# Two cross-attention layers, a ternary FFN and a mixture of experts: first maxima by four heads, halved ternaries, filler matmuls, and a last expert in column halves

### What does this kernel compute?

```python
x = x + tanh(g_xattn[0]) * cross_attention(layernorm(x), ctx)              # 100 queries, 722 keys, 16 heads of 32, D = 512
x = x + tanh(g_ffn[0])   * ternary_ffn(layernorm(x))                       # weights to -1/0/1 by their mean magnitude, activations to 8 bits
x = x + tanh(g_xattn[1]) * cross_attention_with_temperature(layernorm(x))  # maxima, means and variances of the scores -> MLP -> temperature per head
x = x + tanh(g_ffn[1])   * mixture(layernorm(x))                           # softmax router, each of 8 experts takes its 24 best rows
# ternary_ffn: scale = 1 / mean|w|;  wq = clip(round(w * scale), -1, 1) / scale   for w_gate, w_up, w_down
```

### What was edited?

First scores: a step makes four heads of one half of the keys (four row groups, four banks, one set), VectorE takes four maxima in one reduction, and the halves are joined at the end; the scale of the first FFN weights is made in step 2. ScalarE takes the second norm's root before a ternary, makes the ternaries of the down weights in halves between the SiLUs, and loads the Sqrt table after the transposed copies. TensorE gets filler matmuls in the temperature MLP and the router. The last expert's down product, its last load and the output go in column halves.

```diff
+def keep_busy(nc, S, bank, count):
+    for _ in range(count):
+        nc.tensor.matmul(bank[:, 0:BANK], S.ones[:].bitcast(F32R), S.ones[:].bitcast(F32R).unsqueeze(1).broadcast_to([P, BANK // P, P]), start=True, stop=True)
...
-                def first_score(h):
...
-                    if h >= 3:
-                        pe.wait_ge(max0_ready, h - 2)
-                    c, r = h // HPC, DH * (h % HPC)
-                    bank = first_sets[h % 3]
-                    for half in range(2):
-                        last = nc.tensor.matmul(bank[0:NQ, half, 0:KHALF], S.QM[r:r + DH, c, 0, :], KT0[r:r + DH, c, half * KHALF:(half + 1) * KHALF], start=True, stop=True)
+                def first_scores(step):
+                    c, half = divmod(step, 2)
...
+                    else:
+                        pe.wait_ge(max0_ready, step)
...
+                    for g in range(HPC):
+                        rows = slice(g * DH, (g + 1) * DH)
+                        last = nc.tensor.matmul(first_set[0:NQ, g, 0:KHALF], S.QM[rows, c, 0, :], KT0[rows, c, half * KHALF:(half + 1) * KHALF], start=True, stop=True)
                     last.then_inc(score0_mm, 1)
...
-                for p in range(NH // 2):
-                    first_score(2 * p)
-                    first_score(2 * p + 1)
+                for step in range(2 * DC):
+                    first_scores(step)
+                    if step == SUM_STEP:
+                        sum_partitions(0, first_sum_bank).then_inc(first_sum_mm, 1)
                     fill(at, min(end, at + FILL))
...
                 (temperature MLP, after each of its three products)
+                keep_busy(nc, S, big[:, 1, :], 2)
+                keep_busy(nc, S, big[:, 1, :], 2)
+                keep_busy(nc, S, big[:, 1, :], 9)
...
                 (ScalarE)
                 values_out(V1)
+                norms[1].deviation(act)
                 ternary(2, 1)
-                norms[1].deviation(act)
                 values_out(V1 + 1)
...
                     nc.scalar.activation(S.sg[0:NQ, n % 2, :], gu[0:NQ, 2 * (n % 2), :], ACT.Silu, scale=S.gu_step[0:NQ, 0:1]).then_inc(silu_done, 1)
-                ternary(2, 2)
+                    ternary_half(2, 2 + n // 2, n % 2)
                 values_out(V1 + 2)
                 for n in range(NPC):
-                    if n == 1:
-                        table_of(ACT.Sqrt)
-                        ternary(2, 3)
+                    if n == 2:
                         values_out(V1 + 3)
                     act.wait_ge(hqT_mm, n + 1)
                     nc.scalar.activation(S.hqT[:, 4 * n:4 * n + 4, :], ...)
+                table_of(ACT.Sqrt, column=1)
                 norms[2].deviation(act)
...
                 (VectorE, first maxima)
+                    nc.vector.tensor_reduce(S.tops[0:NQ, c, :, half:half + 1], first_set[0:NQ, :, 0:KHALF], axis=AX, op=ALU.max, negate=True).then_inc(max0_ready, 1)
...
+                link(nc.vector.tensor_tensor(S.tops[0:NQ, :, :, 0], S.tops[0:NQ, :, :, 0], S.tops[0:NQ, :, :, 1], ALU.min))
...
                 (mixture, TensorE: before the transposes of x; after them; after the logits; after the transposed affinities; after the ranks)
+                keep_busy(nc, S, ob, 18)
+                keep_busy(nc, S, ob, 1)
+                keep_busy(nc, S, ob, 4)
+                keep_busy(nc, S, ob, 9)
+                keep_busy(nc, S, ob, 2)
...
+                    for half in range(2):
+                        if k == PAIRS - 1:
+                            pe.wait_ge(last_half_in[half], 16)
+                        w = S.expert_place(n)
+                        for t in range(4):
+                            last = nc.tensor.matmul(last_banks[half][t * ST:(t + 1) * ST, 0:HALF], hT[:, p % HT, t, :], w[:, t * D + half * HALF:t * D + (half + 1) * HALF], ...)
...
-                combine(NE - 1)
+                for half in range(2):
+                    pe.wait_ge(last_y, half + 1)
+                    nc.tensor.matmul(fb[0:NQ, half, 0:HALF], scatter[:, NE - 1, :], y_parts[:, (NE - 1) % 2, half * HALF:(half + 1) * HALF], ...)
```

More of the change, by code:

```diff
@@ L310, in trunk_stage @@
         Q = Queries(nc, S, m)
-        score0_mm, max0_ready = sem("score0_mm"), sem("max0_ready")
-        first_sets = [big[:, 2 * k:2 * k + 2, :] for k in range(3)]
+        score0_mm, max0_ready, first_sum_mm = sem("score0_mm"), sem("max0_ready"), sem("first_sum_mm")
+        first_set, first_sum_bank = big[:, 0:HPC, :], big[:, 4, :]
         tops0, y0 = big[:, 5, :], big[:, 5, :]
@@ L367, in trunk_stage @@
                     ("wq", 0): (Q.q_mm, 2), ("wq", 1): (Q.q_mm, 4), ("wo", 0): (T0.y_mm, 1), **{("f", n): (tern_ready, n + 1) for n in range(12)}}
-        SUM_HEAD, SUM_UNITS, SUM_AT = 4, {K1 + 3: 1, K1 + 7: 2}, 400
+        SUM_STEP, SUM_UNITS, SUM_AT = 2, {K1 + 3: 1, K1 + 7: 2}, 400
         FILL_FROM, FILL_TO, FILL = V0 + 1, K1 + 2, 11
@@ L536, in _ @@
                 Q.project(pe, 0, 1, big[:, 5, :], piece("wq", 0))
-                def first_score(h):
-                    if h == 0:
+                def first_scores(step):
+                    c, half = divmod(step, 2)
+                    if step == 0:
                         pe.wait_ge(k_act, len(FIRST_KEYS_ACT))
@@ L542, in first_score @@
                         pe.wait_ge(Q.q_out, 1)
-                    if h == 2:
+                    else:
+                        pe.wait_ge(max0_ready, step)
+                    if step == 2:
                         pe.wait_ge(Q.q_out, 2)
-                    if h >= 3:
-                        pe.wait_ge(max0_ready, h - 2)
-                    c, r = h // HPC, DH * (h % HPC)
-                    bank = first_sets[h % 3]
-                    for half in range(2):
-                        last = nc.tensor.matmul(bank[0:NQ, half, 0:KHALF], S.QM[r:r + DH, c, 0, :], KT0[r:r + DH, c, half * KHALF:(half + 1) * KHALF], start=True, stop=True)
-                    if h == SUM_HEAD:
-                        last = sum_partitions(0, bank[:, 0, :])
+                    for g in range(HPC):
+                        rows = slice(g * DH, (g + 1) * DH)
+                        last = nc.tensor.matmul(first_set[0:NQ, g, 0:KHALF], S.QM[rows, c, 0, :], KT0[rows, c, half * KHALF:(half + 1) * KHALF], start=True, stop=True)
                     last.then_inc(score0_mm, 1)
@@ L564, in _ @@
                 at, end = FILL_FROM * UNIT_MM, FILL_TO * UNIT_MM
-                for p in range(NH // 2):
-                    first_score(2 * p)
-                    first_score(2 * p + 1)
+                for step in range(2 * DC):
+                    first_scores(step)
+                    if step == SUM_STEP:
+                        sum_partitions(0, first_sum_bank).then_inc(first_sum_mm, 1)
                     fill(at, min(end, at + FILL))
                     at = min(end, at + FILL)
-                pe.wait_ge(max0_ready, NH + 1)
+                pe.wait_ge(max0_ready, 2 * DC + 1)
                 pe.wait_ge(bias_v_in, 16)
@@ L675, in _, with table_of @@
             def _(act):
-                def table_of(function):
-                    nc.scalar.activation(S.table[:], S.ones[:, 0:1], function)
+                def table_of(function, column=0):
+                    nc.scalar.activation(S.table[:, column:column + 1], S.ones[:, 0:1], function)
                 def high(dst, src, done):
@@ L715, in ternary, with ternary_half @@
                     nc.scalar.activation(tern[:, n, k, :], piece("f", 4 * n + k), ACT.Sign, bias=S.neg_round[:], saturate=False).then_inc(tern_ready, 1)
+                def ternary_half(n, k, part):
+                    if part == 0:
+                        act.wait_ge(rounded, 4 * n + k + 1)
+                    half = halves[part]
+                    ins = nc.scalar.activation(tern[:, n, k, half], piece("f", 4 * n + k)[:, half], ACT.Sign, bias=S.neg_round[:], saturate=False)
+                    if part == 1:
+                        ins.then_inc(tern_ready, 1)
                 act.wait_ge(ident_done, 2)
@@ L745, in _ @@
                 values_out(V0 + 4)
-                ternary(0, 2)
                 magnitude(1, 1)
                 values_out(V0 + 5)
+                ternary(0, 2)
                 ternary(0, 3)
@@ L889, in _ @@
                 dve.wait_ge(consts_done, 5)
-                for h in range(NH):
-                    if h == SUM_HEAD:
+                for step in range(2 * DC):
+                    c, half = divmod(step, 2)
+                    dve.wait_ge(score0_mm, step + 1)
+                    nc.vector.tensor_reduce(S.tops[0:NQ, c, :, half:half + 1], first_set[0:NQ, :, 0:KHALF], axis=AX, op=ALU.max, negate=True).then_inc(max0_ready, 1)
+                    if step == 0:
+                        magnitude(0, 3)
+                    elif step == SUM_STEP - 1:
                         sum_pieces(0)
[L893 to L896, removed]
+                    elif step == SUM_STEP:
+                        dve.wait_ge(first_sum_mm, 1)
```

(78 more changed lines are left out.)

### What did one profiled run look like?

One profiled execution on the slowest core, in us unless ns is written; L12 is line 12 of the kernel. 1 busy time (PEld: TensorE's weight loads), 2 busy tenths in 40 slices (PEclk: granted clock), 3 DMA queues, 4 the chain that ended last, 5 costly groups with the idle time before them and its releaser, 6 DMA issues.

```text
span 475.9 us, 7525 instructions; the slowest of 8 cores (466.3 to 475.9 us)
## 1 busy us (share of the span) xinstructions
PE 401.9 (84%) x3189; PEld 241.0 (51%) x3189; DVE 155.9 (33%) x297; ACT 153.9 (32%) x248; POOL 7.6 (2%) x30
## 2 busy tenths in 40 slices
PE   3999999988887976864899999887986978978795
PEld 3986668865555545634454545232432533443260
DVE  2447678676726970233221111100001001000100
ACT  4473466894634862233212122001001101010100
POOL 2000000010000000001000000000000000000000
PEclk9989999999978566895899999766757676585756
DMA  8894361599969039208599999999999999999970
GB/s 216 304 342 165 125 248 72 186 257 343 325 203 331 3 131 317 87 2 266 178 299 340 343 343 346 342 348 330 321 348 340 352 344 348 344 313 343 342 279 17
DMA packets 19452, 124.67 MB, mean 262 GB/s; under 512 B 3084, under 2 KB 3220, under 8 KB 4700
## 3 DMA queue, kind: packets, MB, share of 16 engines
q1 hardware_dynamic: 19420, 124.20, 77.6%
HBM read 123.99 MB, written 0.20 MB: 261 GB/s over the span
## 4 chain that ended last, share of the span: by engine, by line
DMA 28%; PE 23%; DVE 1%; SPq 1%; ACT 1%; issue 1%
DMA ring<-in_moe_gate 28%; PE moe_gu L1162 8%; PE moe_fb L1185 8%; PE moe_rb L1162 2%; PE moe_yb L1162 2%; PE moe_ob L1200 1%; SPq L1398 1%; PE moe_gu L1146 1%; PE moe_yb L1134 0%; DVE work L1287 0%; PE moe_rb L1129 0%; PE moe_fb L1154 0%; ACT KT L1239 0%; DVE best L1286 0%; DVE x L1326 0%
## 5 line engine op out<-in xcount | busy, mean ns | idle before, releaser
L1162 PE MATMUL moe_gu<-ring,xe 128*32 128x512 f32 x512 | 85.8, 752 | 19.0 <-DMA ring<-in_moe_gate 18.0
L1185 PEld LDWEIGHTS moe_fb<-both,KT 128*128 128x128 f32 x512 | 76.8, 237 | 35.3 <-issue 33.3
L1309 DVE COPY KT<-moe_gu 128x512 f32<-128x512 f32 x32 | 22.1, 692 | 204.0 <-PE moe_gu L1162 204.0
L1185 PE MATMUL moe_fb<-both,KT 128*128 128x24 f32 x512 | 80.0, 309 | 0.5 <-ACT KT L1245 0.5
L1245 ACT COPY KT<-moe_gu 128x512 f32<-128x512 f32 x32 | 18.6, 586 | 117.6 <-PE moe_gu L1162 117.6
L499 PE MATMUL trunk_big<-w,ctxT 128*128 128x512 f32 (+1 forms) x144 | 41.8, 440 | 0.1
L1162 PEld LDWEIGHTS moe_gu<-ring,xe 128*32 128x32 f32 x512 | 12.7, 119 | 52.3 <-issue 50.0
L499 PEld LDWEIGHTS trunk_big<-w,ctxT 128*128 128x128 f32 (+1 forms) x144 | 28.0, 202 | 12.2 <-issue 5.3
L1162 PE MATMUL moe_rb<-ring,hT 128*32 128x512 f32 x128 | 25.0, 882 | 4.9 <-DMA ring<-in_moe_down 3.9
L1251 ACT ACTIVATE sg<-moe_fb 128x96 f32<-128x96 f32 x32 | 8.0, 250 | 64.4 <-PE moe_fb L1185 64.4
L254 ACT ACTIVATE work<-trunk_big 128x1200 f32<-128x1200 f32 x16 | 18.8, 1172 | 27.0 <-PE trunk_big L246 27.0
(11 more groups left out here) (192 smaller groups left out, 404.5 us busy)
## 6 DMA issues: line engine op xcount, KB each, us to landing
ring<-in_moe_gate SPq DMA_DIRECT2D x32, 1024.0 KB, 32.5
ring<-in_moe_up SPq DMA_DIRECT2D x32, 1024.0 KB, 32.4
ring<-in_moe_down SPq DMA_DIRECT2D x32, 1024.0 KB, 32.6
ring<-in_ffn SPq DMA_DIRECT2D x12, 1024.0 KB, 7.6
ring<-in_kv SPq DMA_DIRECT2D x3, 1024.0 KB, 13.9
ring<-in_wq SPq DMA_DIRECT2D x2, 1024.0 KB, 9.4
ring<-in_wo SPq DMA_DIRECT2D x2, 1024.0 KB, 11.9
ring<-in_ctx SPq DMA_DIRECT2D x4, 361.0 KB, 7.5
```

The costliest lines, as they stand in the source:

```text
L1162: last = nc.tensor.matmul(bank[t * ST:(t + 1) * ST, :], operand(t), w[:, t * BANK:(t + 1) * BANK], start=start, stop=stop)
L1185: last = nc.tensor.matmul(fb[:, p % 2, at:at + CAP], parts[:, 2 * (p % 2) + k, t * P:(t + 1) * P], both[:], start=True, stop=True)
L1309: nc.vector.tensor_copy(parts[:, 2 * (p % 2) + 1, :], gu[:, (2 * p + 1) % 3, :]).then_inc(up_out, 1)
```

### What were the times without the change?

| what | value |
|---|---|
| profiled execution: time, span of its slowest core | 477.84 us, 475.9 us |
| spans of the cores | 466.3 to 475.9 us |
| TensorE busy | 401.9 us (84%) |
| VectorE, ScalarE busy | 155.9 us (33%), 153.9 us (32%) |
| DMA moved | 124.67 MB, mean 262 GB/s |
| chain of waits, largest shares | DMA of gate pieces 28%, matmuls of gate/up 8%, turning matmuls 8% |
| maxima of the first scores (line 898) | 16 reductions, 905 ns each |
| first scores begin, their maxima are transposed | 34.55 us, 69.41 us |
| mixture stage begins | 212.9 us |
| last matmul on an expert piece ends | about 469.1 us |

### What was expected?

DMA was taken to set the end, at share 1.00 from 298 to 450 us. First attention 5.5, FFN 6, fillers 2 and tail 1 sum to 14.5 us, less one or two, giving 462 us, range 454 to 469.

### What happened to the run time?

Faster: a run takes 2.8% less time than it did.

The changed kernel took 463.02 us in the median of 4 runs (458.59 to 466.12), the kernel before, beside it, 474.62 us. On each side one execution was in a slower state of the chip (466.12 and 489.64 us), and the ratio leaves these out. The ratio of the two is 0.9722, 95% interval 0.967 to 0.9774: faster by 2.8%. The profiled execution took 464.03 us, the span of its slowest core (6) is 462.1 us; the eight spans go from 448.0 to 462.1 us.

The account below looks back on a forecast made before the run.

Parts of the forecast that it names:

- The end follows the start of the mixture, since DMA sets it.: Expert loading: DMA is saturated, so trunk and router savings move the loading and the end forward by about as much.
- First attention, 5.5 us: First attention: score steps at about 0.9 us save 4 us; the scale wait and the group after it give 1.5 us.
- FFN, 6 us: Ternary FFN: earlier root removes most of a 2.07 us wait; moving ternaries and table load saves about 4 us.
- One or two us off for FFN pieces that will not come earlier.: Deduction from the 14.5 us of summed savings: one or two us lost because FFN pieces arrive no earlier.
- Fillers, 2 us: Router starts 2.3 us later but gains up to 3.5 us at full clock; temperature MLP gains 1 us.
- The way to a slower kernel that the prediction named: Router: 18 fillers at half clock, 0.43 us each, delay it 5.5 us, trunk gains lost; 480 us; slower 0.05.
- Tail, 1 us: End of the kernel: copy, combine, sum and store done in halves save 1 us.

### Why was the prediction right, and which of its steps were not?

The prediction was 462 us, the measurement 463.02. The main cause of the gain is that the first attention and the FFN give the mixture its start sooner, and the saturated loading of the expert pieces moves with it: with these two parts alone the kernel took 461.1 us (ratio 0.9746 to the kernel before), and the DMA moved 339 GB/s at a share of 1.00 in the experts' stretch before and after. That the number came out within about 1 us is partly luck: in the stretches of the profile the first attention and the tail gave more than was put in the sum, the fillers next to nothing, and the rounds of the first attention took back more, and these errors cancel.

*The end follows the start of the mixture, since DMA sets it.* Right in the main. The mixture began 12.4 us sooner in the mean over the cores (13.9 in the median), and the mean span fell by 14.8 us, of which the tail explains about 3. (The profiled execution of the kernel before was a long one; by the medians of the times the gain is 11.6 us.) It is not exact: when the expert loads were held back, the mixture began 1.9 us sooner in the mean and the mean span stayed.

*First attention, 5.5 us (a step of scores in 0.9 us instead of 1.47, and the wait for the scale).* The mechanism was right and the size too small: the phase gained 7.0 us. Eight score instructions on four row groups took 0.87 us (0.9 was put in the sum), which is 4.8 us over eight steps instead of 4; the other 2.2 us are left for the wait for the scale and the slow group behind it, where 1.5 was put. The way to the 0.9 had a slip: 2400 columns at the rate of eight instructions of 361 columns in 1.47 us take 1.22 us, not 1.0. That row was no rate of single instructions either. One head alone takes 1.45 us for its four instructions and two heads on two row groups 1.47 us for eight, so two row groups already ran at once before the change. One after another the eight would take 2.9 us, and on four row groups they took 0.87, a factor of 3.3. The Trainium skill, "TensorE: Matmul & The Clock Gate", section "Why this matters for your kernels", gives matmuls of 32 rows on four distinct row groups a speed-up of 3.07 at 512 columns; the trace is near it, with float32 and 361 columns. With the old first scores put back the kernel took 465.92 us, ratio 0.9839 instead of 0.9722.

*FFN, 6 us (the root earlier, ternaries and table load out of the way of the transposed copies).* Right in its own stretch, 6.3 us: the wait for the root fell from 2.07 to 0.27 us and the 2.90 us ahead of the second down product were gone. With ScalarE's old order put back the stretch took 29.55 us again; the ratio, 0.9732 with an interval of 0.9598 to 0.9866, could not show it at the end, so what these 6.3 us are worth there stays open.

*One or two us off for FFN pieces that will not come earlier.* This step failed: about the right size for the wrong reason, by luck. 2.6 us were given back (median), up to 5.7 us on a core, but it was TensorE that halted 0.4 to 3.2 us on five of eight cores in a run of matmuls without a semaphore, at the lower clock afterwards, beside expert loads. Holding back these loads until the first attention's last product left one such halt, of 0.26 us, and took the time from 459.21 to 455.97 us. The wait was for instructions, by its timing: on each core that halted TensorE went on 1.26 to 1.50 us after the end of a transfer of the instruction queue. Why that transfer began late on some cores, and on one only in the kernel before, stays open. The Trainium skill, "Runtime: NRT & Kernel Launch", section "Instruction fetch mechanics", describes that an engine's sequencer fetches its instructions in 16 KiB blocks over a DMA queue of its own, a cost that it calls "mostly hidden". The trace agrees in size (26 transfers, 0.43 MB in all); hidden it was not on the cores that halted.

*Fillers, 2 us (half from a router at full clock, less their delay, and half in the temperature MLP).* This step failed in the router, by the clock that it gave the fillers. The 18 fillers ahead of it were put at 0.26 us each, 4.6 us; they took 4.35 us on one core, where the granted clock was 1.00 throughout, 5.77 to 5.96 us on five, and 7.05 us on two (on one of these the clock stood at 0.50 for the first 4 us), so that the router, which was to be shortened by 1 us, took 15.33 us instead of 14.48 (13.75 to 16.47 by core; 14.58 in the median of a second execution). In the second attention, where 1 us was expected of the fillers in the temperature MLP, the stretch fell from 72.05 to 71.34 us, and to 69.41 in the second execution; without fillers, with the first attention and the FFN changed alone, it was 71.84. At the end nothing of either is seen: without any filler the ratio was 0.9719 (0.9576 to 0.9861), with all of them 0.9722 and 0.9716, though the mean granted clock was 0.02 lower without. The way to a slower kernel that the prediction named, fillers at half clock that hold up the router by 5.5 us, happened in part: 0.39 us each and 4.8 us (7.05 less 2.26), on two of eight cores, and the higher clock behind gave 2.8 us of it back.

*Tail, 1 us (copy, combine, sum and store in halves).* Undersized. From the landing of the last expert piece to the first store it was 5.61 us before and 2.27 us after, in the median of the cores: about 3.3 us. To the end of the span it was 9.68 and 6.45 us, so the second store costs next to nothing. The copy, sum and store that the term counted are 1.9 us of it (3.09 to 1.23 us from the last product to the store; 2.63 to 1.22 on the slowest cores). The rest lies between the landing and the end of the last product, of which only half is left to do once the last half has landed. With the first attention and the FFN changed alone it was 5.61 us, with the halves added 2.18 us, so it comes from the halves. Some 0.5 us of the 3.8 us in the experts' stretch lie ahead of the last landing, and without the halves the stretch was also 2.2 us shorter than before (239.1 for 241.3), with the same code in it; this part stays open.

### What carries over to other kernels?

Where a saturated stream sets the end, look for what lets the stream start, and price a change by the stretch ahead of that point; a higher clock inside the stream bought nothing that these runs can tell, 0.855 for 0.835 at about the same time. The work behind the last landing is on the path whole: cut it, and its load, in pieces. Fillers that run ahead of work on the path must end before that work is ready at the lower clock, not at the full one. When the metric is the slowest core, look at the spread as well as the mean: one wait ahead of the expert loads left the mean span at 450.9 and 450.8 us and took 3.2 us off the time.

### What did the runs show that was not expected?

TensorE can stand still for 0.3 to 3.3 us in straight matmul code without a semaphore, on some cores and not on others: late in the first attention on five and six of eight cores in two executions of the changed kernel, with expert loads beside it, and on one (0.26 us) with these held back. Two cores still halted earlier in that run, for 1.16 and 0.85 us. In the packets of these traces each late halt ends 1.3 to 1.6 us after a transfer of the instruction queue. And behind the same 2.4 us of idle time the granted clock stayed at 1.00 on core 0 and fell to 0.50 on core 6 of one execution, so that the same 18 fillers took 4.35 and 7.05 us.
